# First rows of each stage loaded by the stage ahead, and the gated stream of the projection made elsewhere

### What does this kernel compute?

```python
mod = (silu(c) @ wmod).reshape(2, 6, 1, -1)
sa, ca, ga, sb, cb, gb = (mod[:, s] for s in range(6))   # ga, gb: magnitude at least 0.25
h = layernorm(x) * (1 + ca) + sa
x = x + ga * (h + attention(layernorm(h)))               # 8 heads, full causal, plus a geometric term
h = layernorm(x) * (1 + cb) + sb
y = h
for l in range(2):                                       # two layers
    y = y + local_attention(shift_token(y) @ wqkv[l]) @ wo[l]
    y = y + gated_gelu(layernorm(shift_token(y)) @ w1[l] + b1[l]) @ w2[l] + b2[l]
x = x + gb * y
```

### Which lines change?

It does five things. The first two tiles of a local attention stage, and the first two groups of a feed-forward stage, are loaded by the stage ahead, into buffers that lie on the modulation table, whose rows of the first phase and the projection are no longer needed by then; for that the table's order becomes slot, batch, channel. The feed-forward stage has two group buffers in place of one. The folding of the scales into the rotary table in layer 1 is done by the feed-forward stage ahead, before its last group, and the clearing of `k_t` and `v` is halved. In the first phase GpSimd multiplies the stream by its gate while it stores it in `h1`, in place of ScalarE's copy. In the projection TensorE adds x, multiplying it by the identity into the same PSUM bank as the projection; the small product of mean and scale goes from VectorE to GpSimd. The diff, without the renamed semaphores and the reindexed reads of the table:

```diff
-        self.mod = sb("mod", [P, B, 6, C])
+        self.mod = sb("mod", [P, 6, B, C])
+
+
+        rows = self.mod[:, :, :, :].rearrange("p s b c -> p (s b) c")
+        self.h_local = rows[:, 0:B, :]
+        self.h_ff = rows[:, B:B + 2 * GT, :].rearrange("p (a t) c -> p a t c", a=2)
...
-                with pool.Fori(0, GROUPS) as n:
+                def fetch(n):
                     pool.wait_ge(q["x_used"], n + START)
                     pool.dma_start(xin[:, :, :], row_tiles(io["x"])[:, ds(n * GT, GT), :]).then_inc(x_in, 16)
+
+                def scales(n):
                     for k, (given, done) in enumerate((("var1", "rstd1"), ("var2", "rstd2"))):
                         pool.wait_ge(q[given], n + 1 + START)
                         pool.tensor_tensor(rstd[:, k, :], var[:, k, :], S.half[:, 0:GT], ALU.pow).then_inc(q[done], 1)
+
+                def keep_gated(n):
+                    pool.wait_ge(q["h_ready"], n + 1 + START)
+                    pool.tensor_tensor(S.h1[:, ds(n * GT, GT), :], h_now[:, :, :], mod(n, 2), ALU.mult).then_inc(q["h_kept"], 1)
+
+                fetch(0)
+                scales(0)
+                with pool.Fori(1, GROUPS) as n:
+                    fetch(n)
+                    keep_gated(n - 1)
+                    scales(n)
+                keep_gated(GROUPS - 1)
...
-                    act.activation(S.h1[:, ds(n * GT, GT), :], h_now[:, :, :], ACT.Copy).then_inc(q["h_kept"], 1)
...
                         n = 2 * i + p
-                        sp.wait_ge(q["x_added"], n - 1 + START)
+                        sp.wait_ge(q["mm_done"], n - 1 + START)
                         fetch_x(n, p)
-                        sp.wait_ge(q["mm_done"], n - 1 + START)
                         fetch_o(n, p)
                         send(n - 2)
                 for p in range(2):
                     send(GROUPS - 2 + p)
+                sp.wait_ge(q["x2_done"], 1 + P0 + START)
+                load_tile(sp, S, 0, 0)
+                load_tile(sp, S, 1, 1)
                 sp.wait_ge(q["x1_out"], 16 * GROUPS + START)
...
-                def add_x(n, p):
-                    pool.wait_ge(x_in[p], 16 * (n // 2 + 1) + START)
-                    pool.wait_ge(q["x_gated"], n + 1 + START)
-                    pool.tensor_tensor(x1(n), x1(n), xin[:, p, :, :], ALU.add).then_inc(q["x_added"], 1)
-
                 def scale(n, p):
                     pool.wait_ge(q["var"], n + 1 + START)
                     pool.tensor_tensor(rstd[:, p, :], rstd[:, p, :], S.half[:, 0:GT], ALU.pow).then_inc(q["rstd"], 1)
+                    pool.wait_ge(q["rstd"], n + 1 + START)
+                    pool.tensor_tensor(offset[:, p, :], centre[:, p, :], rstd[:, p, :], ALU.mult).then_inc(q["offset_ready"], 1)
 
                 def shift(n, p):
...
-                add_x(0, 0)
-                add_x(1, 1)
                 scale(0, 0)
                 with pool.Fori(0, GROUPS // 2 - 1) as i:
                     for p in range(2):
                         n = 2 * i + p
-                        add_x(n + 2, p)
                         scale(n + 1, 1 - p)
...
                 def project(n, p, b):
+                    pe.wait_ge(x_in[p], 16 * (n // 2 + 1) + START)
+                    pe.wait_ge(q["x1_ready"], n - 1 + P0 + START)
+                    for t in range(0, GT, 2):
+                        pe.matmul(y_ps[:, p, t:t + 2, :], S.ident[:, :], xin[:, p, t:t + 2, :], start=True, stop=False)
                     pe.wait_ge(o_in[p], 16 * CC * (n // 2 + 1) + START)
-                    pe.wait_ge(q["x1_ready"], n - 1 + P0 + START)
                     for t in range(GT):
                         for k in range(CC):
-                            last = pe.matmul(y_ps[:, p, t, :], ot[:, p, k, t * P:(t + 1) * P], w_gated[:, b, k, :], start=k == 0, stop=k == CC - 1)
+                            last = pe.matmul(y_ps[:, p, t, :], ot[:, p, k, t * P:(t + 1) * P], w_gated[:, b, k, :], start=False, stop=k == CC - 1 and t % 2 == 1)
...
-                def gate_x(n):
-                    dve.tensor_tensor(x1(n), x1(n), mod(n, 2), ALU.mult).then_inc(q["x_gated"], 1)
-
                 def residual(n, p):
                     c = Counter(dve, q["chain"], 2, n)
 
                     dve.wait_ge(q["normed"], n - 1 + P0 + START)
-                    dve.wait_ge(q["x_added"], n + 1 + START)
                     dve.wait_ge(q["mm_done"], n + 1 + START)
                     dve.tensor_tensor(x1(n), x1(n), y_ps[:, p, :, :], ALU.add).then_inc(q["x1_ready"], 1)
                     dve.wait_ge(q["x1_ready"], n + 1 + P0 + START)
                     dve.memset(carrier[:, :], 0.0)
                     c.link(ln_stats(dve, c, stats, mv[:, p, :, :], carrier[:, :],
                                     lambda t: [S.h1[:, ds(n * GT + t, 1), :].rearrange("p t c -> p (t c)")]))
+                    dve.tensor_scalar(centre[:, p, :], mv[:, p, :, 0], -1.0, None, ALU.mult)
                     dve.tensor_scalar(rstd[:, p, :], mv[:, p, :, 1], EPS, None, ALU.add).then_inc(q["var"], 1)
                     c.closed()
-
-                def centre(n, p):
-                    dve.wait_ge(q["rstd"], n + 1 + START)
-                    dve.scalar_tensor_tensor(offset[:, p, :], mv[:, p, :, 0], -1.0, rstd[:, p, :], ALU.mult, ALU.mult).then_inc(q["offset_ready"], 1)
 
                 def modulate(n, p):
...
-                        gate_x(n + 2)
-                        centre(n, p)
                         residual(n + 1, 1 - p)
...
+def load_tile(eng, S, t, p):
+
+    load_shifted(eng, S.h_local[:, p:p + 1, :], S.x2, slot(t), 1, S.local_in[p])
+
+
+def load_group(eng, S, n, p):
+
+    load_shifted(eng, S.h_ff[:, p, :, :], S.x3, slot(n * GT), GT, S.ff_in[p])
+
+
+def fold_scales(dve, S, W, layer):
+
+    q = S.local
+    dve.wait_ge(q["tables"], 16 * 8 * (layer + 1) + START)
+    for k in range(4):
+        dve.tensor_tensor(W.table[:, k, :, :], W.table[:, k, :, :], W.scale[:, k:k + 1, :].to_broadcast([P, NT, LD]), ALU.mult).then_inc(q["folded"], 1)
...
-                load_shifted(sp, h[:, 0, :, :], S.x2, slot(0), 1, h_in[0])
-                load_shifted(sp, h[:, 1, :, :], S.x2, slot(1), 1, h_in[1])
                 with sp.Fori(1, TILES // 2) as i:
                     for p in range(2):
 
                         sp.wait_ge(q["ht_ready"], at(2 * i + p) - 1 + START)
-                        load_shifted(sp, h[:, p, :, :], S.x2, slot(2 * i + p), 1, h_in[p])
+                        load_tile(sp, S, 2 * i + p, p)
+                for p in range(2):
+                    sp.wait_ge(q["y_read"], at((p + 1) * GT) + START)
+                    load_group(sp, S, p, p)
...
-                dve.memset(k_t[:, :, :, :], 0.0).then_inc(q["setup"], 1)
-                dve.memset(v[:, :, :], 0.0).then_inc(q["setup"], 1)
-                dve.memset(S.x3[:, 0, :], 0.0)
-                dve.memset(S.x3[:, XS, :], 0.0)
                 make_low_input(0, 0)
                 make_low_input(1, 1)
-                dve.wait_ge(q["tables"], 16 * 8 * (layer + 1) + START)
-                for k in range(4):
-                    dve.tensor_tensor(table[:, k, :, :], table[:, k, :, :], scale[:, k:k + 1, :].to_broadcast([P, NT, LD]), ALU.mult).then_inc(q["folded"], 1)
+                if layer == 0:
+                    fold_scales(dve, S, W, 0)
+                dve.memset(k_t[:, :, 1, :], 0.0).then_inc(q["setup"], 1)
+                dve.memset(v[:, 1, :], 0.0).then_inc(q["setup"], 1)
+                if layer == 0:
+                    dve.memset(S.x3[:, 0, :], 0.0)
+                    dve.memset(S.x3[:, XS, :], 0.0)
...
-                load_shifted(sp, h[:, :, :], S.x3, slot(0), GT, q["h_in"])
...
-                def fetch(n):
-                    sp.wait_ge(q["h_used"], at(n) + START)
-                    load_shifted(sp, h[:, :, :], S.x3, slot(n * GT), GT, q["h_in"])
-
-                fetch(1)
-                with sp.Fori(2, GROUPS) as n:
-                    fetch(n)
-                    if out is not None:
-                        send(n - 2)
+                with sp.Fori(1, GROUPS // 2) as i:
+                    for p in range(2):
+                        n = 2 * i + p
+                        sp.wait_ge(q["h_used"], at(n) - 1 + START)
+                        load_group(sp, S, n, p)
+                        if out is not None:
+                            send(n - 2)
+                if out is None:
+                    sp.wait_ge(q["y_done"], at(1) + START)
+                    load_tile(sp, S, 0, 0)
+                    load_tile(sp, S, 1, 1)
...
-                with dve.Fori(0, LAST) as n:
-                    group(n, True)
-                group(LAST, False)
+                with dve.Fori(0, GROUPS // 2 - 1) as i:
+                    for p in range(2):
+                        group(2 * i + p, p, True)
+                group(LAST - 1, 0, True)
+                if layer + 1 < DEPTH:
+                    fold_scales(dve, S, W, layer + 1)
+                group(LAST, 1, False)
```

(75 more changed lines are left out.)

### What does the profiler show before the change?

How to read it: one execution, slowest core, us unless ns; L and a number is a source line. 1 busy time by engine, 2 the same in 40 slices (tenths; PEclk the granted TensorE clock), 3 DMA queues, 4 the chain that set the end, 5 groups by cost and what they waited for, 6 DMA issues and landing times. The chain is left out here.

```text
span 2894.7 us, 45406 instructions
## 1 busy us (share of the span) xinstructions
PE 2549.8 (88%) x14072; PEld 1542.4 (53%) x14072; DVE 2194.7 (76%) x4596; ACT 1558.3 (54%) x3447; POOL 563.3 (19%) x388
## 2 busy tenths in 40 slices
PE   4995999999999999943999999669969999995998
PEld 2443333333333333322677777458847777773877
DVE  4776999999999999846788888435558888883565
ACT  0221666766667667711666666434426666663443
POOL 0110010101101110134333333100013333330000
PEclk7997999999999999976999999889989999998999
DMA  2335244445444554244100000020020000001121
GB/s 85 110 110 140 84 134 109 124 127 141 119 112 124 127 138 118 75 160 133 51 9 9 9 8 7 30 101 17 15 60 9 8 9 9 9 4 37 57 62 40
DMA packets 123905, 204.92 MB, mean 71 GB/s; under 512 B 22560, under 2 KB 71008, under 8 KB 120400
## 3 DMA queue, kind: packets, MB, share of 16 engines
q1 hardware_dynamic: 109040, 163.96, 20.3%
q0 software_dynamic: 8832, 21.80, 2.6%
q10 hardware_dynamic: 5920, 17.75, 1.6%
HBM read 125.30 MB, written 54.26 MB: 62 GB/s over the span
## 5 line engine op out<-in xcount | busy, mean ns | idle before, releaser
L751 PE MATMUL o_ps<-probs,vx 128*33 128x512 f32 (+3 forms) x2560 | 545.4, 548 | 0.0
L802 ACT ACTIVATE probs<-st_ps 128x512 f32<-128x512 f32 (+3 forms) x640 | 339.2, 530 | 314.3 <-PE st_ps L736 180.7
L853 DVE SCALAR_TENSOR_TENSOR geo_x<-geo_rows,kp_t 128x512 f32<-128x512 f32 (+3 forms) x640 | 437.7, 708 | 4.0 <-ACT probs L804 4.0
L832 DVE TENSOR_REDUCE chunk_max<-a_ps 128x1 f32<-128x512 f32 (+3 forms) x640 | 358.9, 602 | 41.9 <-PE a_ps L719 35.3
L804 ACT ACTIVATE probs<-geo_x 128x512 f32<-128x512 f32 (+3 forms) x640 | 360.9, 564 | 12.9 <-DVE geo_x L859 12.9
L1227 PE MATMUL local_in_ps<-w_local,local_ht 128*128 128x512 f32 x1152 | 322.5, 417 | 9.7 <-ACT local_sq L1369 5.3
L1388 ACT ACTIVATE local_probs<-local_s_ps,local_bias,local_inv 128x256 f32<-128x256 f32 x512 | 282.6, 563 | 13.9 <-DVE local_bias L1483 13.9
L1663 PE MATMUL ff_ag_ps<-ff_ht_parts,w 128*128 128x512 f32 (+1 forms) x1056 | 259.9, 405 | 33.6 <-DVE ff_gate L1772 25.4
L719 PE MATMUL a_ps<-k,q 96*128 96x512 f32 (+3 forms) x640 | 237.6, 445 | 43.3 <-DVE chunk_max L832 35.6
L1395 ACT ACTIVATE local_pt<-local_pt_ps 128x512 f32<-128x512 f32 x256 | 152.4, 596 | 208.9 <-PE local_pt_ps L1285 200.8
L751 PEld LDWEIGHTS o_ps<-probs,vx 128*33 128x33 f32 x2560 | 124.2, 112 | 260.4 <-issue 186.9
(11 more groups left out here) (171 smaller groups left out, 3848.8 us busy)
## 6 DMA issues: line engine op xcount, KB each, us to landing
geo_rows<-geo SPq DMA_DIRECT2D x64, 512.0 KB, 7.5
q<-q_parts SPq DMA_DIRECT2D x48, 256.0 KB, 4.2
k<-k_parts SPq DMA_DIRECT2D x48, 256.0 KB, 6.3
piece_lo<-in_pieces POOLq DMA_DIRECT2D x15, 768.0 KB, 5.9
weight_parts<-piece_hi SPq DMA_DIRECT2D x15, 768.0 KB, 3.4
weight_parts<-piece_lo SPq DMA_DIRECT2D x15, 768.0 KB, 6.0
raw<-out_t SPq DMA_DIRECT2D x128, 64.0 KB
shares_in<-shares SPq DMA_DIRECT2D x64, 128.0 KB, 4.6
```

Of the source, the lines that this page charges most:

```text
L751: ins = pe.matmul(o_ps[kind * HALF:kind * HALF + VW, g % 2, off:GTOK], vx[s][:, j, :], probs[:, i % PSLOTS, kind, off:GTOK], start=j == 0, ...
L802: act.activation(probs[:, s % PSLOTS, 0, off:GTOK], st_ps[:, (b * NB + s) % STBANKS, off:GTOK], ACT.Exp).then_inc(q["st_used"], 1)
L832: dve.reduce_max(chunk_max[:, it, c:c + 1], a_ps[:, n % ABANKS, 0:width], AX.X).then_inc(q["a_used"], 1)
L853: ins = dve.scalar_tensor_tensor(out[:, off:GTOK], geo[:, 1, at], kp_t[:, j, ds(b, 1)].rearrange("p o -> p o"), geo[:, 0, at], ALU.add, AL ...
```

### What were the times without the change?

| | |
|---|---|
| median of 3 runs | 2889.11 us (2885.9 to 2897.32) |
| the profiled execution | 2896.74 us, span 2894.7 us |
| busy: TensorE (PE), its weight load (PEld) | 2549.8 us (88%), 1542.4 us (53%) |
| busy: VectorE (DVE), ScalarE (ACT), GpSimd (POOL) | 2194.7 us (76%), 1558.3 us (54%), 563.3 us (19%) |
| mean granted clock of TensorE | 0.942 of full speed |

### What was predicted before the run?

At stage hand-overs neither TensorE nor VectorE was taken to bound the kernel: both wait for first rows by DMA. Gains 28 + 17 + 10 + 12 + 9 - 2 = 74 us gave 2815 us, range 2793 to 2843.

### What happened to the run time?

New time over old: 0.9851, so faster.

The changed kernel takes 2847.14 us (median of 4 runs, 2846.59 to 2847.76), against 2889.11 us before: a ratio of 0.9851, with an interval of 0.983 to 0.9871. It is 42 us faster, where 74 were forecast, and lies above the range that was given.

The account below looks back on a forecast made before the run.

Parts of the forecast that it names:

- the price of 2 us: First phase: GpSimd's multiplication may hold VectorE some 2 us per group, mostly with slack there; 2 us lost.
- a lower clock: Whole kernel: filled pauses lower the granted clock from 0.942 to about 0.90, ending near 2920 us; slower: 0.02.
- The early loads of feed-forward: Feed-forward starts: loading both groups during local attention removes waits, about 28 us in the first layer, 17 in the second.
- local attention of layer 1: Its start: early load and folding moved ahead give 15 us less about 3 in the last feed-forward group: 12.
- layer 1 of feed-forward: Second layer's feed-forward start: the 15.24 us wait and the second group's short wait vanish, 17 us.
- Projection: Residuals every 5.5 to 6 us instead of about 7.7, without gating multiplication and add; weight loads hold part: 9 us.
- the start of local attention in layer 0: Load issued at 1348.83 lets TensorE start at 1359.18; the early load should give back about 10 us.

### Why was the forecast wrong?

The forecast was 2815 us, in a range of 2793 to 2843; measured were 2847.14 us. Its direction and most of its sum held: 76 us of gains were forecast against 2 us of loss. One term, the loss, was mis-sized by a factor of 14.

The main cause of the shortfall: GpSimd's gating multiplication in the first phase costs 28.3 us there, where 2 were allowed. The phase ends at 281.98 us in place of 253.72. With that one instruction moved by some microseconds, behind the power of the next group and into a wait of VectorE, a group went from 27.90 us back to 23.96, the phase ended 26.7 us earlier, and the kernel went from 0.9851 to 0.9762 of the time before. That is 69 us gained (64 to 74 by the interval), so nine tenths of the forecast gains show in the medians; the 78.6 us that the marks of three stretches give are of two single executions.

- The step that failed was the price of 2 us for the multiplication that GpSimd does in the first phase, with the reason that VectorE "mostly has slack there". The slack was real, 4.11 us ahead of each first rotation, but the multiplication did not lie in it. GpSimd began it right after the second power of a group (its step of the norm), when VectorE subtracts what rounding leaves of q and k (the low parts), ahead of the normalisation that TensorE waits for. The subtraction took 2.99 us in place of 0.68 beside the multiplication's 2.36, and the whole 2.31 us reached the next group. An average of idle time was taken for slack at the point where the instruction falls; the order of GpSimd's instructions and the neighbouring rows of VectorE would have told. The trace before had the price too: in the projection a product on VectorE took 0.15 us with GpSimd idle and 2.30 us beside a GpSimd addition of 2.33.
- The second part was not thought of in this place: TensorE's late transposes make pauses of 1.25 and 2.41 us, and the mean granted clock, 1.00 from 84 to 228 us before, falls to 0.93 from 90 to 257. Some of the multiplications then run at the lower of the two levels (0.50 from 112 to 114 us, 1.2 GHz in place of 2.4): four of them took 2.90 us in place of 1.88. That is 1.65 us per group. Holding VectorE by an instruction of its own, with GpSimd's multiplication out of the way, brought slow multiplications back (3.57 us, 28.76 us per group); filling the pauses with idle work kept the clock at 1.00 and left 26.26 us per group, 2.30 above the 23.96 before. So about 2.3 of the 3.9 us are VectorE's delay and 1.65 the clock.
- That a lower clock would be the strongest way to a slower kernel was half right: it fell, but in the phase that got new pauses and not where pauses were filled. Over the whole span it rose, from 0.942 to 0.951.
- The early loads of feed-forward were forecast at 28 us in layer 0 and, with local attention of layer 1, 40 us in all: 37.6 came. In layer 1 of feed-forward 17 were forecast and 21.3 came. The waits of 14 to 15 us for the rows are gone from the trace.
- Projection and the start of local attention in layer 0 were forecast at 9 + 10 us: 19.7 came. The residuals follow one another in 5.1 to 5.3 us, and two of them are held while weights are loaded, as was said. The reason given was partly wrong: the small product of 2.30 us was put down to GpSimd's addition of x, which the change takes away, but it lay beside GpSimd's addition of the shift vector, which stays. It left VectorE's path because the product itself went to GpSimd, where it takes 0.20 us. That the term came out was in this part luck.

The Trainium skill, "SBUF — State Buffer", section "Who interferes with whom", says that a VectorE instruction with two inputs in SBUF contends with a GpSimd instruction that reads SBUF, and that the order of issue decides which of the two blocks. This case's traces agree on the contention: the subtraction has two such inputs, took 2.31 us longer beside a multiplication of 2.36 us, and ended 0.56 us behind it. Which was issued first they do not show; the subtraction's record begins 0.07 us ahead. By contrast, in the projection before the change a residual with one input in PSUM took its usual 1.21 us beside an addition of GpSimd that began 0.02 us after it and took 2.35.

### What carries over to other kernels?

Work given to GpSimd is priced by the VectorE instruction that it falls beside, not by GpSimd's idle share: look for a wait of VectorE that lies between the two engines' own hand-overs (here 4 us ahead of the first rotation, right behind a power that VectorE has asked for) and put it there. Where TensorE is nearly always busy, price a delay that makes new pauses of one or two microseconds at more than its length, since the multiplications behind them can run at the lower clock: here 2.3 us of delay cost 3.9. Loading the first rows of a stage in the stage ahead gave back its wait almost whole: of the waits for transfers ahead of the first instructions, none is left at the four starts.

### What did the runs show that was not expected?

- Pauses as short as 1.25 and 2.41 us per group, in a stretch where TensorE is otherwise busy, brought the mean granted clock from 1.00 to 0.93, and one pause of 1.42 us per group, as before the change, did not.
- With idle multiplications put into the pauses TensorE did more in less time: 353 multiplications in 132 us at 1.00, some 30 of them idle ones, against 322 in 141 us at 0.93, over windows with the same count of VectorE's instructions (231 each).
- Attention, the same code in all kernels, took 1006.2 to 1022.4 us in the seven profiled executions, so that small changes are better read from the marks of their own stage than from the span.
